# Two rooms for the squares, the last step moved by ScalarE, and w_qkv loaded in two halves

### Which function is being tuned?

```python
x = x + conv_ref(_gn(x), w_qkv, b_qkv, kln_w, kln_b, vln_w, vln_b)

# _gn: 32 groups of 8 channels, mean and variance over a group's channels and all tokens
# conv_ref, with 16 heads of 16 channels:
qkv = einsum('bchw,oc->bhwo', x, w_qkv) + b_qkv          # 768 outputs for each token
q, k, v = split(qkv.reshape(b, n, 16, 48), 3, axis=-1)
k = (k - mean) / (std + 1e-5) * kln_w + kln_b            # over the 16 of a head, ddof=1
v = (v - mean) / (std + 1e-5) * vln_w + vln_b
kv = einsum('bnhd,bnhe->bhde', k, v) / n                 # one 16 x 16 matrix per head
out = einsum('bnhd,bhde->bnhe', q, kv)
```

### What was edited?

- `w_qkv` is loaded by two DMAs of 384 KB instead of one of 768 KB: the first four of its eight blocks by SP, as SP's first DMA, ahead of the small table; the other four by ScalarE, ahead of the DMAs that ScalarE issued before. TensorE waits for the second half before the fifth block.
- `sq` has two rooms (`SQS = 2`), used in turn. `squares(s)` waits for `summed` of step s - 2.
- `RELOADED` is 22 instead of 20, so `KEPT` is 10 instead of 12, which frees the space for the second room.
- The last step's sums are moved from PSUM to `kv` by ScalarE (`move_last`), without a bias; TensorE adds the bias with one more product for each of the two tiles. Its squares go to `sq` instead of to `ys`.
- The unread products ahead of the group mean are 3, 4, 4 and 2 (13), released with 15, 12, 9 and 6 units of statistics left, instead of 4, 4, 3 and 3 (14) with 12, 9, 6 and 3 left.

```diff
-RELOADED = 20
+RELOADED = 22
+SQS = 2
+    weights = w_qkv.rearrange("(t p) c -> p t c", p=PAIR)
-        sq = sb("sq", [P, GT * KV], fp32)
+        sq = sb("sq", [P, SQS * GT * KV], fp32)
         def squares_at(s):
-
-            return ys[:, :, :].rearrange("p i t -> p (i t)")[:, 0:GT * KV] if s == STEPS - 1 else sq[:, :]
+            i = s % SQS
+            return sq[:, i * GT * KV:(i + 1) * GT * KV]
...
+                sp.dma_start(wt[:, 0:PAIRS // 2, 0:C], weights[:, 0:PAIRS // 2, :]).then_inc(weights_in, 16)
                 sp.dma_start(tab2, consts[0:PAIR, C_KEPT:C_QL]).then_inc(pair_tables_in, 16)
-                sp.dma_start(wt[:, :, 0:C], w_qkv.rearrange("(t p) c -> p t c", p=PAIR)).then_inc(weights_in, 16)
...
+                act.dma_start(wt[:, PAIRS // 2:, 0:C], weights[:, PAIRS // 2:, :]).then_inc(weights_too, 16)
                 act.dma_start(rows, k_rows).then_inc(rows_in, 16)
...
+            def move_last(tiles):
+                s = STEPS - 1
+                act.wait_ge(kv_done, s - KVS + 1)
+                act.wait_ge(projected, s + 1 + tiles.start)
+                nc.scalar.activation(kv[:, s % KVS, tiles, :, 0:J],
+                                     sums_of(s)[:, tiles, :].rearrange("p t (h j) -> p t h j", j=J),
+                                     ACT.Copy).then_inc(last_moved, 1)
+
             def squares(s, tiles=ALL):
-                act.wait_ge(biased, s + 1 + tiles.start)
                 if s == STEPS - 1:
-
-                    act.wait_ge(split_ready, len(JOBS))
-                elif s >= 1:
-
-                    act.wait_ge(summed, s)
+                    act.wait_ge(last_moved, 1 + tiles.start)
+                else:
+                    act.wait_ge(biased, s + 1)
+                if s >= SQS:
+
+                    act.wait_ge(summed, s - SQS + 1)
...
             for tiles in LAST_TILES:
+                move_last(tiles)
+            for tiles in LAST_TILES:
                 squares(STEPS - 1, tiles)
...
-            for tiles in LAST_TILES:
-                add_bias(STEPS - 1, tiles)
             invert(STEPS // 2 - 2)
...
             for t in range(PAIRS):
+                if t == PAIRS // 2:
+                    pe.wait_ge(weights_too, 16)
...
+                if s == STEPS - 1:
+                    pe.matmul(o, minus_scale[:, :], bias_rows[:, :], start=True, stop=False)
                 if not begun:
-                    project(o, u, half, t, 0, True, False)
+                    project(o, u, half, t, 0, s < STEPS - 1, False)
...
-            for left, count in ((12, 4), (9, 4), (6, 3), (3, 3)):
+            for left, count in ((15, 3), (12, 4), (9, 4), (6, 2)):
```

More of the change, by code:

```diff
@@ L232, in build @@
         weights_in = sem("weights_in")
+        weights_too = sem("weights_too")
         rows_in = sem("rows_in")
@@ L300, in build @@
         biased = sem("biased")
+        last_moved = sem("last_moved")
         squared = sem("squared")
```

### What did one profiled run look like?

The page is one execution under the profiler, slowest core; times in us unless marked ns, Lnnn a source line. Parts: engine busy times, 40 slices in busy tenths (PEclk is TensorE's granted clock), DMA queues, the critical chain, the costliest instruction groups (busy, mean ns, idle before and its releaser), DMA issues.

```text
span 333.0 us, 8108 instructions; the slowest of 8 cores (330.6 to 333.0 us)
## 1 busy us (share of the span) xinstructions
PE 308.3 (93%) x3415; PEld 158.6 (48%) x3415; DVE 216.8 (65%) x286; ACT 217.4 (65%) x326; POOL 180.0 (54%) x220
## 2 busy tenths in 40 slices
PE   7691899999999999999999899999789999999996
PEld 7650344444555545554454454555454444444443
DVE  0469789959999999999999999999950000000000
ACT  1032088899879788697876897884406656565664
POOL 3205468436999989999897998996600000000000
PEclk9555599999999999999999999999999999999999
DMA  6999999200201222012211200000005555555555
GB/s 115 307 325 319 326 323 319 94 0 0 63 6 63 67 65 64 7 63 65 65 25 42 66 2 2 3 2 5 2 2 193 213 195 208 205 199 210 192 216 193
DMA packets 16989, 40.21 MB, mean 121 GB/s; under 512 B 2224, under 2 KB 3256, under 8 KB 16952
## 3 DMA queue, kind: packets, MB, share of 16 engines
q1 hardware_dynamic: 16592, 39.64, 35.7%
q10 hardware_dynamic: 360, 0.04, 0.1%
HBM read 22.90 MB, written 16.78 MB: 119 GB/s over the span
## 4 chain that ended last, share of the span: by engine, by line
PE 48%; POOL 23%; DVE 18%; issue 4%; ACT 3%; DMA 3%; SPq 0%; ACTq 0%; DVEq 0%
POOL kv L510 9%; DVE stats L724 8%; POOL xw L491 5%; PE prod L1091 5%; PE prod L1090 5%; PE prod L1095 5%; POOL early L491 4%; DVE sigma L822 4%; PE prod L1011 3%; PE prod L1013 3%; PE prod L1012 3%; DMA early<-in_w_qkv 3%; PE blend L1090 3%; PE blend L1091 3%; PE blend L1095 3%
## 5 line engine op out<-in xcount | busy, mean ns | idle before, releaser
L634 ACT ACTIVATE sq<-kv 128x960 f32<-128x960 f32 x63 | 63.0, 1000 | 31.0 <-DVE sigma L822 30.7
L822 DVE TENSOR_REDUCE sigma<-sq 128x64 f32<-128x960 f32 x63 | 72.1, 1145 | 1.8
L510 POOL TENSOR_TENSOR kv<-kv,sig_kv 128x512 f32<-128x512 f32 x62 | 65.6, 1060 | 7.2 <-DVE sig_kv L829 7.2
L491 POOL TENSOR_TENSOR xw<-ys,xw 128x512 f16<-128x512 f32 (+1 forms) x43 | 49.4, 1151 | 21.2 <-ACT xw L612 14.0
L656 ACT ACTIVATE kv<-prod,shift,out_scale 128x512 f32<-128x512 f32 (+1 forms) x42 | 32.3, 772 | 21.6 <-PE prod L1095 21.6
L1011 PE MATMUL prod<-w_hi,xw 128*128 128x480 f16 x118 | 43.4, 367 | 2.7 <-POOL early L491 1.6
L1013 PE MATMUL prod<-w_hi,xw 128*128 128x480 f16 x118 | 43.2, 366 | 0.0
L1012 PE MATMUL prod<-w_lo,xw 128*128 128x480 f16 x118 | 43.2, 366 | 0.0
L816 DVE TENSOR_TENSOR kv<-prod,bias 128x960 f32<-128x960 f32 (+1 forms) x33 | 36.3, 1102 | 0.5 <-PE prod L1013 0.4
L724 DVE BATCH_NORM_STATS2 stats<-xw 128x6 f32<-128x512 f32 x43 | 26.4, 680 | 12.0 <-DMA xw<-in_x 11.8
L606 ACT ACTIVATE ys<-xw,y_shift,y_scale 128x512 f32<-128x512 f32 x40 | 31.9, 800 | 0.0
(11 more groups left out here) (205 smaller groups left out, 565.3 us busy)
## 6 DMA issues: line engine op xcount, KB each, us to landing
out<-kv SPq DMA_DIRECT2D x63, 256.0 KB, 2.1
xw<-in_x SPq DMA_DIRECT2D x21, 512.0 KB, 17.3
early<-in_x SPq DMA_DIRECT2D x10, 512.0 KB, 3.6
kv<-in_x SPq DMA_DIRECT2D x9, 512.0 KB, 19.2
early<-in_w_qkv SPq DMA_DIRECT2D x1, 768.0 KB, 9.7
kv<-in_x SPq DMA_DIRECT2D x3, 256.0 KB, 6.1
xw<-in_x SPq DMA_DIRECT2D x1, 256.0 KB, 19.8
out<-kv SPq DMA_DIRECT2D x2, 128.0 KB, 1.9
```

Source lines behind the costliest of these rows:

```text
L491: nc.gpsimd.tensor_tensor(y_lo(u, a)[:, tok], ys[:, q % YS, tok], y_hi(u, a)[:, tok], ALU.subtract).then_inc(split_ready, 1)
L510: nc.gpsimd.tensor_tensor(v, v, sig_kv[:, s % SIGS, :, :, None].to_broadcast([P, GT, HEADS, D]), ALU.mult).then_inc(v_scaled, 1)
L634: nc.scalar.activation(squares_at(s).rearrange("p (t h j) -> p t h j", t=GT, j=J)[:, tiles, :, :], kv[:, s % KVS, tiles, :, 0:J], ACT.Squa ...
L822: dve.tensor_reduce(sigma[:, s % SIGS, tiles, :], squares_at(s).rearrange("p (t h j) -> p t h j", t=GT, j=J)[:, tiles, :, :], AX.X, ALU.ad ...
```

### What were the times without the change?

| | us |
|---|---|
| median of 3 runs (333.39 to 334.75) | 333.87 |
| the profiled execution | 334.7 |
| its span, slowest core (core 3) | 333.0 |
| spans of the other cores | 330.6 to 332.6 |

### Faster or slower?

Faster: a run takes 1.7% less time than it did.

| | before, us | after, us |
|---|---|---|
| median of 6 runs each | 333.88 (333.39 to 334.75) | 327.98 (327.66 to 329.16) |
| the profiled execution | 334.7 | 329.02 |
| its span, slowest core | 333.0 (core 3) | 327.3 (core 1) |
| spans of the other cores | 330.6 to 332.6 | 324.4 to 326.1 |

The ratio is 0.9827, with a 95% interval of 0.9809 to 0.9846: 5.9 us less. The forecast was 7 us less (326.9 us); its size holds within 1.1 us, but two of its terms don't, and they err in opposite directions.

The account below looks back on a forecast made before the run. The prediction took TensorE to pace the steps, with stalls and a late VectorE held by waits for squares and inversion. It summed -3.9 - 2.7 - 0.4 = -7.0 us to 326.9 us, outer range 324.0 to 330.6.

Parts of the forecast that it names:

- Stalls of TensorE: In the steps, 3.9 of TensorE's 4.85 us of stalls would be won; bounds 1.0 and 4.85.
- (a): In VectorE's steps, a sum always finds its squares ready, which saves 0.17 us a pair.
- (b): In the steps, roots and GpSimd's part start sooner, so the inversion no longer waits; 0.16 us a pair.
- Lateness at the end: At step 62, VectorE's addition would catch up with TensorE, which saves 2.7 us; bounds 0.5 and 3.0.
- My 0.6: At step 62, VectorE's addition would start 0.6 us behind TensorE instead of 3.4.
- the inversion still waits: In the steps, GpSimd is inside a 1.1 us operation when the roots come; 4.2 us won, 329.7 us, chance 0.13.
- Weights in halves: At the start, sooner issue and small DMAs queued behind half the weights about cancel: 0, bounds -1.6 and +1.2.
- the rival's mechanism: At the start, small DMAs behind the weights hold TensorE, so the setup slides by 1.2 us: 328.1 us, chance 0.13.
- Unread products: Before the group mean, 13 products instead of 14 bring the mean 0.4 us sooner: -0.4, bounds -0.8 and 0.
- Last step: At the end, ScalarE's move costs 0, as VectorE's two additions lay under the inversion's wait; bounds -0.3 and +0.8.
- reloads: In the steps, eleven reloads instead of ten, issued by SP, cost 0, at most +0.5 us.
- the slower rival: In the window, TensorE's clock falls from 2.4 to 1.2 GHz after idling; 336 us at 18 us, chance 0.02.

Follow-up runs that it names:

- the shift: The changed kernel with the jobs of normalising (normalise, high, low) asked for one step earlier each, on ScalarE and GpSimd; ratio 0.979 (0.9766 to 0.9813).

### Why was the prediction right, and where it was wrong?

- **Stalls of TensorE: -3.9, measured -3.93** (and -3.85 with the rooms alone). Right in size, and in place: 3.1 us of it fall between the accumulations after steps 23 and 47, among the chores. There the pairs without a chore took VectorE 5.05 us and now take 4.72, which is the 0.33 us of (a) and (b). The path was only in part the one given. The prediction had TensorE wait for PSUM banks, that is for additions. Those were 1.2 us of its idle time; 2.3 us were for GpSimd's rests, which come late when the roots or the inversion do, because GpSimd works in order. The 3.9 was also a choice between bounds of 1.0 and 4.85 and not a sum, so that it fits to 0.03 us is luck.
- **Lateness at the end: -2.7, measured -0.82. Wrong.** The step that failed is "VectorE's pair is 4.63 us, 0.45 under TensorE's", and with it "9 pairs at 0.45 us each". It also took "GpSimd has 131.1 us of work, less than 137.1" as enough to let GpSimd off. In three pairs of four, additions still follow one another after 5.18 to 5.20 us, in the fourth after 4.77. The sum over 8 steps, outside the chores, is 20.3 us against TensorE's 20.2: nothing to catch up with. Before it was 5.18 + 5.19 + 5.19 + 4.98 = 20.5 us. So outside the chores part (a) of the working, with (b), was worth 0.2 us in 8 steps, not 4 x 0.33. The 4.96 us that it started from was a pair of the last steps, without rests; after the change that same pair does take 4.65 us. Step 62 is late by 228.63 - (224.05 + 0.82 + 1.21) = 2.55 us, before 3.37, where the prediction wanted 1.5 at most. With the shift it is 1.42 us. My 0.6 is reached by no kernel: even there VectorE adds step 61 0.8 to 0.9 us after its projection.
- **The rival "the inversion still waits"** had the mechanism: GpSimd is inside one of its long operations when the roots come (it waits for them 1.3 us in all, before 6.0). It was wrong on the price: it took half of the stalls away as well, and these were won in full. Its 329.7 us and the forecast's 326.9 have the measured 328.0 between them. What I held against it, the 1.29 us of idle time in the earlier trace rows, was a row of the very last steps, where the rests (`low`) have ended. Some steps earlier the same operation had no idle time ahead of it and came 5.20 us after the one before it (timeline of GpSimd in the kernel before, core 3):

```profile
212.50 0.47 POOL L498 TENSOR_TENSOR kv<-sigma,eps_h 128x128 f32<-128x128 f32 x1
...
217.70 0.46 POOL L498 TENSOR_TENSOR kv<-sigma,eps_h 128x128 f32<-128x128 f32 x1
```

  A row was taken for typical that stood where the pattern ends.
- **Weights in halves: 0, measured -1.0 on a core, 0.9 to 1.5 us in the metric alone.** Wrong by size, inside the bounds (-1.6 to +1.2). The two effects said to cancel are not of one size: the small DMAs do come late (the rival's mechanism is there), yet having them early wins nothing. Both were priced by the weights' product, and the start of the steps follows VectorE's statistics of x instead.
- **Unread products: -0.4, measured -0.5** by the medians (ratio 0.9985, 0.03 to 1.0 us). It agrees, loosely.
- **Last step: 0, and reloads: 0.** Right: 6.53 us against 6.54, and a ratio of 1.0011 whose interval reaches from no change to 0.7 us.
- **Rest: the mix and the tail** did not move (92.14 against 92.12 us). The clock in the window stayed at its upper level, so the slower rival did not come.

For the profiled execution the sum said 327.7 us. With 1.88 us of lateness that did not go, and 0.95 us instead of 0.4 won at the start of its slowest core, it becomes 329.0, which is what it took (329.02). The median lies 1.1 us over its forecast. That it lies so near is in part luck: 1.9 us too much for the lateness and about 1 us too little for the halves stand against each other.

### What carries over to other kernels?

Whoever shortens one engine's share of a loop asks what the pair costs on each other engine, its waits included, in the middle of the loop; a sum of busy times is a floor and not a pace. Two engines that hand results back and forth should each have other work queued right behind what they hand over: here one missing operation at that place cost GpSimd 0.67 us in 8 steps, and moving it gave 1.9 us. And the chain that ended last can point at the pacer where busy times are equal (GpSimd 19 to 29% and VectorE 9 to 18% by the core, at 57.5 and 57.6 us busy in the first stretch), but its shares move by ten points and more between the cores of one execution. It gives a suspect; a small operation added to that engine alone gives the proof.

### What did the runs show of the hardware?

The same 768 KB landed sooner as two DMAs from two engines: the later one 5.7 to 7.9 us after issue, by the core, instead of 7.1 to 9.7. On core 6 of the halves TensorE waited 1.22 us for its first inputs, and 32 products of the weights then took 6.70 us at the lower of its two levels (granted clock 0.50 from 10 to 12 us); on core 5, where it didn't wait, they took 3.78 us (1.00). A wait alone doesn't decide it: core 1 of before waited 1.37 us, and 29 of them took 3.56 us. A memset of 128 x 256 costs 0.22 us of VectorE's pair; on GpSimd it takes 0.27 us from its start to the next operation's. ScalarE's move of the last step out of PSUM, 128 x 480 with gaps, takes 0.5 us, no more than its squares of that size.
